# Scores and the own keys' values product in three fp32r passes on split operands

### Which function is being tuned?

```python
q, k, v = x @ Wq.T, x @ Wk.T, x @ Wv.T           # 32 heads of queries, 8 of keys and values, D = 128
q, k = rope(rmsnorm(q)), rope(rmsnorm(k))
k_all = concat([k_cache[block_table], k])        # 512 + 32 keys per sequence
v_all = concat([v_cache[block_table], v])
scores = q @ k_all.T / sqrt(128)                 # cached keys at or beyond cache_seqlens masked
o = softmax(scores) @ v_all
x = x + o @ Wo.T
...                                              # then a gated MLP and two linear layers, each with low-rank adapters
```

### What does the change do?

The queries, the keys of a pair, the own probabilities' block pattern and the own values are each split into a rounded fp32r part (ScalarE) and the remainder (VectorE). The scores become three fp32r passes (low x high, high x high, high x low) over the same two column ranges, and the own keys' product three fp32r passes instead of one fp32 matmul. That product moves from behind the values of the unit's last pair to the second pair of the next unit, after the output projection's head. The own probabilities are normalised by ScalarE instead of VectorE. The pattern `diag` shrinks from 4 x 128 columns to 4, read with zero stride, and the rounded queries have one buffer (remainders two). Room for rounded keys, queries and pattern comes from the last quarter of `b_gu`, which is now loaded after the last `unit_done`; the remainders of the keys have three buffers of a whole unit.

```diff
@@ -162,7 +164,11 @@
         ATT_OUT = 2 * HQH * HID + 4 * HQH * P
         att = ExitStack()
-        sb(att, "pad0", [P, REST_FIRST])
+        sb(att, "pad0", [P, 2 * PRE_GROUPS * F])
+        k_hi = sb(att, "k_hi", [P, KH_BUFS, NPP + 1, PSIZE], F32R)
+        q_hi = sb(att, "q_hi", [P, HKH, P], F32R)
+        own_hi = sb(att, "own_hi", [P, HKH, P], F32R)
+        sb(att, "pad6", [P, 2 * F - KH_BUFS * KEYS - 2 * HKH * P])
         vc0 = sb(att, "vc0", [P, CHUNKS, HKH * D])
         wo_hi = sb(att, "wo_hi", [P, HQH, HID], F32R)
         wo_lo = sb(att, "wo_lo", [P, HQH, HID], F32R)
...
@@ -188,9 +194,23 @@
...
+        vown_hi = sb(att, "vown_hi", [P, 2, D], F32R)
         vc = (vc0, vc1)
         kc = (kc0, kc1, kc2)
         att.close()
+
+        split = ExitStack()
+        sb(split, "pad7", [P, REST_FIRST + 2 * CHUNKS * HKH * D + ATT_OUT])
+        kl0 = sb(split, "kl0", [P, NPP + 1, HKH * PSIZE], F32R)
+        q_lo = sb(split, "q_lo", [P, 2, HKH, P], F32R)
+        sb(split, "pad8", [P, 24])
+        kl1 = sb(split, "kl1", [P, NPP + 1, HKH * PSIZE], F32R)
+        kl2 = sb(split, "kl2", [P, NPP + 1, HKH * PSIZE], F32R)
+        kl = (kl0, kl1, kl2)
+        vown_lo = sb(split, "vown_lo", [P, 2, D], F32R)
+        sb(split, "pad9", [P, 2 * KEYS + 2 * L + HKH * S])
+        own_lo = sb(split, "own_lo", [P, HKH, P], F32R)
+        split.close()
         first = ExitStack()
         xt_hi = sb(first, "xt_hi", [P, TILES, KT, P], F32R)
...
@@ -567,14 +593,17 @@
             lead = -B % K_BUFS
             for b in range(lead):
                 gather(b, 1, (B + b) % K_BUFS)
-            with sp.Fori(0, GROUPS) as g:
+            def load_b_gu(g, m, row):
+                sp.dma_start(b_gu[RANK * m:RANK * m + RANK, g].rearrange("p o w f -> p (o w f)"),
+                             t["b_gu"][bass.ds(row, 1)].rearrange("o p c -> (o p) c")).then_inc(bgu_in, 16)
+
+            with sp.Fori(0, PRE_GROUPS) as g:
                 found = adapters(g * SEQ_PER_GROUP, SEQ_PER_GROUP, 15)
                 for j in range(2 * K_BUFS):
                     gather(2 * K_BUFS * g + lead + j, 1, j % K_BUFS)
                     for m in range(SEQ_PER_GROUP * j // (2 * K_BUFS), SEQ_PER_GROUP * (j + 1) // (2 * K_BUFS)):
-                        sp.dma_start(b_gu[RANK * m:RANK * m + RANK, bass.ds(g, 1)].rearrange("p o w f -> p (o w f)"),
-                                     t["b_gu"][bass.ds(found[m], 1)].rearrange("o p c -> (o p) c")).then_inc(bgu_in, 16)
-            for b in range(lead + 2 * K_BUFS * GROUPS, B):
+                        load_b_gu(bass.ds(g, 1), m, found[m])
+            for b in range(lead + 2 * K_BUFS * PRE_GROUPS, B):
                 gather(b, 1, (B + b) % K_BUFS)
             def load_f(f, j):
...
@@ -593,6 +622,9 @@
                 for j, r in enumerate(adapters(g * SEQ_PER_GROUP, SEQ_PER_GROUP, 15)):
                     sp.dma_start(a_gu_raw[:, bass.ds(g * SEQ_PER_GROUP + j, 1)].rearrange("p o w c -> p (o w c)"),
                                  t["a_gu"][bass.ds(r, 1)].rearrange("o p c -> (o p) c")).then_inc(agu_in, 16)
+            sp.wait_ge(unit_done, UNITS)
+            for m, row in enumerate(adapters(PRE_GROUPS * SEQ_PER_GROUP, SEQ_PER_GROUP, 15)):
+                load_b_gu(slice(PRE_GROUPS, GROUPS), m, row)
             sp.wait_ge(pv_done, HKH * (UNITS - 1))
             load_f(0, 0)
             sp.wait_ge(bgu_in, 16 * B)
...
@@ -718,13 +750,16 @@
                 else:
                     pe.wait_ge(masked, n)
                 if g == 0:
-                    pe.wait_ge(k_in[u % K_BUFS], 16 * (NPP + 1) * (u // K_BUFS + 1))
-                    pe.wait_ge(q_in[u % 2], 16 * (u // 2 + 1))
-                keys = kc[u % K_BUFS]
-                cols = slice(PSIZE * g, PSIZE * g + PSIZE)
-                nc.tensor.matmul(sc[:, SC0:512], q[:, u % 2, g, :], keys[:, 0:NPP // 2, cols], start=True, stop=True)
-                nc.tensor.matmul(sc[:, 512:SC0 + KEYS], q[:, u % 2, g, :], keys[:, NPP // 2:NPP + 1, cols],
-                                 start=True, stop=True).then_inc(scored, 1)
+                    pe.wait_ge(q_lo_made, u + 1)
+                pe.wait_ge(k_lo_made, n + 1)
+                khi = k_hi[:, n % KH_BUFS]
+                klo = kl[u % K_BUFS][:, :, PSIZE * g:PSIZE * g + PSIZE]
+                qhi, qlo = q_hi[:, g, :], q_lo[:, u % 2, g, :]
+                for o, pages in ((sc[:, SC0:512], slice(0, NPP // 2)), (sc[:, 512:SC0 + KEYS], slice(NPP // 2, NPP + 1))):
+                    nc.tensor.matmul(o, qlo, khi[:, pages], start=True, stop=False)
+                    nc.tensor.matmul(o, qhi, khi[:, pages], start=False, stop=False)
+                    last = nc.tensor.matmul(o, qhi, klo[:, pages], start=False, stop=True)
+                last.then_inc(scored, 1)
             def turn_probs(n):
                 u, g = divmod(n, HKH)
...
@@ -755,11 +790,14 @@
                     last = nc.tensor.matmul(o_ps[:, u % 2, g * P:(g + 1) * P], vc[u % 2][:, c, D * g:D * g + D],
                                             pT[:, n % 2, c * P:(c + 1) * P], start=(g == 0 and c == 0), stop=False)
                 last.then_inc(pv_done, 1)
-                if g == HKH - 1:
-                    pe.wait_ge(own_made, u + 1)
-                    pe.wait_ge(vown_in[u % 2], 16 * (u // 2 + 1))
-                    nc.tensor.matmul(o_ps[:, u % 2], vown[:, u % 2], own_diag[:].rearrange("p g c -> p (g c)"),
-                                     start=False, stop=True).then_inc(unit_done, 1)
+
+            def own_values(u):
+                pe.wait_ge(own_lo_made, u + 1)
+                pe.wait_ge(vown_lo_made, u + 1)
+                hi, lo = (o[:].rearrange("p g c -> p (g c)") for o in (own_hi, own_lo))
+                nc.tensor.matmul(o_ps[:, u % 2], vown_lo[:, u % 2], hi, start=False, stop=False)
+                nc.tensor.matmul(o_ps[:, u % 2], vown_hi[:, u % 2], hi, start=False, stop=False)
+                nc.tensor.matmul(o_ps[:, u % 2], vown_hi[:, u % 2], lo, start=False, stop=True).then_inc(unit_done, 1)
             def output(s, h):
                 b = s % 2
...
@@ -789,10 +827,14 @@
                     scores(n + 2)
                 if n >= OUT_LAG:
                     output((n - OUT_LAG) // PAIRS, (n - OUT_LAG) % PAIRS)
+                if n % HKH == 1 and n > HKH:
+                    own_values(n // HKH - 1)
                 values(n)
                 if n + 1 < ALL_PAIRS:
                     turn_probs(n + 1)
             for j in range(ALL_PAIRS - OUT_LAG, ALL_PAIRS):
+                if j == ALL_PAIRS - OUT_LAG + 2:
+                    own_values(UNITS - 1)
                 output(j // PAIRS, j % PAIRS)
...
@@ -1041,6 +1083,35 @@
                 nc.scalar.activation(probs[:, n % 2, 0:KEYS], probs[:, n % 2, 0:KEYS], ACT.Exp, bias=minv[:, n % 2:n % 2 + 1],
                                      scale=-1.0, accum_out=psum_[:, n % 2:n % 2 + 1]).then_inc(exped, 1)
+            def split_q(u):
+                act.wait_ge(q_in[u % 2], 16 * (u // 2 + 1))
+                if u >= 1:
+                    act.wait_ge(scored, HKH * u)
+                nc.scalar.copy(q_hi[:], q[:, u % 2]).then_inc(q_hi_made, 1)
+
+            def split_k(n):
+                u, g = divmod(n, HKH)
+                if g == 0:
+                    act.wait_ge(k_in[u % K_BUFS], 16 * (NPP + 1) * (u // K_BUFS + 1))
+                if n >= KH_BUFS:
+                    act.wait_ge(scored, n - KH_BUFS + 1)
+                nc.scalar.copy(k_hi[:, n % KH_BUFS], kc[u % K_BUFS][:, :, PSIZE * g:PSIZE * g + PSIZE]
+                               ).then_inc(k_hi_made, 1)
+
+            def norm_own(n):
+                act.wait_ge(inverted, n + 1)
+                u, g = divmod(n, HKH)
+                if g == 0 and u >= 1:
+                    act.wait_ge(own_turned, u)
+                nc.scalar.activation(own_probs[:, S * g:S * g + S], probs[:, n % 2, L:KEYS], ACT.Copy,
+                                     scale=rinv[:, n % 2:n % 2 + 1]).then_inc(own_normed, 1)
+
+            def split_own(u):
+                act.wait_ge(own_made, u + 1)
+                nc.scalar.copy(own_hi[:], own_diag[:]).then_inc(own_hi_made, 1)
+                act.wait_ge(vown_in[u % 2], 16 * (u // 2 + 1))
+                nc.scalar.copy(vown_hi[:, u % 2], vown[:, u % 2]).then_inc(own_hi_made, 1)
+
             def read_pt(n):
                 act.wait_ge(probs_turned, n + 1)
                 if n >= 2:
...
@@ -1100,11 +1171,27 @@
                     nc.scalar.activation(minv[:, 0:1], trig[:, 0:1], ACT.Exp)
                 if blk + 1 < len(BLOCK_ORDER) and 3 <= tile < 3 + KT:
                     split_w(blk + 1, tile - 3)
-                if i in (PASSES - 4, PASSES - 3):
-                    exps(i - PASSES + 4)
+                if i == PASSES - 5:
+                    split_q(0)
+                    split_k(0)
+                if i == PASSES - 4:
+                    split_k(1)
+                    exps(0)
+                if i == PASSES - 3:
```

(70 more changed lines are left out.)

### Where does the old version spend its time?

The page is one execution under the profiler, slowest core; times in us unless marked ns, Lnnn a source line. Parts: engine busy times, 40 slices in busy tenths (PEclk is TensorE's granted clock), DMA queues, the critical chain, the costliest instruction groups (busy, mean ns, idle before and its releaser), DMA issues.

```text
span 1478.0 us, 27083 instructions
## 1 busy us (share of the span) xinstructions
PE 1467.7 (99%) x8062; PEld 1235.0 (84%) x8062; DVE 900.2 (61%) x2211; ACT 701.8 (47%) x1556; POOL 549.6 (37%) x567
## 2 busy tenths in 40 slices
PE   8999999999999999999999999999999999999998
PEld 5888888888888888888888888888888888888886
DVE  6798888848766666666677666666663311114753
ACT  5677777746544444444465444444444111113420
POOL 1677777745444434444444444443440000000000
PEclk9999999999999999999999999999999999999999
DMA  7234344598766667666799887887653443230001
GB/s 273 92 108 143 108 143 125 159 320 256 214 192 193 197 195 199 197 198 199 209 290 242 218 220 219 213 217 208 199 160 115 139 130 101 79 107 1 0 0 57
DMA packets 269706, 245.19 MB, mean 166 GB/s; under 512 B 38082, under 2 KB 237010, under 8 KB 266130
## 3 DMA queue, kind: packets, MB, share of 16 engines
q1 hardware_dynamic: 236946, 145.81, 34.7%
q0 software_dynamic: 30912, 88.45, 20.8%
q10 hardware_dynamic: 1728, 9.44, 1.7%
HBM read 210.59 MB, written 27.26 MB: 161 GB/s over the span
## 4 chain that ended last, share of the span: by engine, by line
PE 97%; DVE 1%; ACT 1%; DMA 1%; issue 0%; ACTq 0%
PE o_ps L755 15%; PE sc L726 8%; PE pt_ps L735 7%; PE sc L725 7%; PE mm L697 6%; PE mm L693 6%; PE mm L694 6%; PE out_ps L774 4%; PE out_ps L773 4%; PE out_ps L772 4%; PE o_ps L761 4%; PE bank L843 3%; PE bank L847 3%; PE bank L839 3%; PE bank L853 3%; PE tn L709 2%
## 5 line engine op out<-in xcount | busy, mean ns | idle before, releaser
L1041 ACT ACTIVATE probs<-probs,rows 128x544 f32<-128x544 f32 x256 | 191.9, 750 | 245.1 <-DVE rows L1281 243.8
L755 PEld LDWEIGHTS o_ps<-pT,vc 128*128 128x128 f32 x2048 | 266.2, 191 | 28.4 <-ACT pT L1048 7.4
L1673 POOL DMA_INDIRECT vc<-in_vcache,vrow x256 | 253.1, 989 | 78.2 <-issue 78.2
L755 PE MATMUL o_ps<-pT,vc 128*128 128x128 f32 x2048 | 271.1, 275 | 0.7 <-ACT pT L1048 0.7
L1281 DVE CUSTOM_DVE_ANT_0 probs<-sc,mask 128x544 f32<-128x544 f32 x256 | 185.4, 724 | 139.4 <-PE sc L726 137.4
L1048 ACT COPY pT<-pt_ps 128x512 f32<-128x512 f32 x256 | 149.9, 585 | 149.2 <-PE pt_ps L735 148.6
L1671 POOL DMA_DIRECT2D vown<-v_d x64 | 48.0, 750 | 376.7 <-PE o_ps L761 376.7
L726 PE MATMUL sc<-kc,q 128*128 128x288 f32 x512 | 166.0, 406 | 0.0
L693 PE MATMUL mm<-w_hi,xt_lo 128*128 128x512 f32 x384 | 159.3, 415 | 1.4 <-ACT w_hi L999 1.3
L697 PE MATMUL mm<-w_lo,xt_hi 128*128 128x512 f32 x384 | 152.0, 396 | 2.0 <-DVE w_lo L1230 2.0
L735 PE MATMUL pt_ps<-ident,probs 128*128 128x128 f32 x1024 | 153.6, 273 | 0.0
(11 more groups left out here) (176 smaller groups left out, 2480.5 us busy)
## 6 DMA issues: line engine op xcount, KB each, us to landing
kc<-in_kcache SPq DMA_DIRECT2D x1024, 64.0 KB
q_d<-stage SPq DMA_DIRECT2D x64, 256.0 KB, 2.4
q<-q_d POOLq DMA_DIRECT2D x64, 256.0 KB, 4.5
w_raw<-in_wqkv SPq DMA_DIRECT2D x11, 1024.0 KB, 5.7
wo_raw<-in_wo ACTq DMA_DIRECT2D x8, 1024.0 KB, 7.7
w_f<-in_w_gu SPq DMA_DIRECT2D x11, 512.0 KB, 4.2
b_gu<-in_b_gu SPq DMA_DIRECT2D x32, 172.0 KB, 5.6
a_gu_raw<-b_gu SPq DMA_DIRECT2D x10, 512.0 KB, 5.5
```

Of the source, the lines that this page charges most:

```text
L755: last = nc.tensor.matmul(o_ps[:, u % 2, g * P:(g + 1) * P], vc[u % 2][:, c, D * g:D * g + D], pT[:, n % 2, c * P:(c + 1) * P], start=(g = ...
L1041: nc.scalar.activation(probs[:, n % 2, 0:KEYS], probs[:, n % 2, 0:KEYS], ACT.Exp, bias=minv[:, n % 2:n % 2 + 1], scale=-1.0, accum_out=psu ...
L1673: nc.gpsimd.indirect_dma_start(out=vc[u % 2][:, i, :], out_offset=None, in_=t["vcache"], in_offset=bass.IndirectOffsetOnAxis(ap=vrow[:, u, ...
```

### How long did it take before?

| | before |
|---|---|
| time, median of 3 (lowest to highest) | 1480.44 us (1480.12 to 1482.45) |
| the profiled execution | 1479.79 us, span 1478.0 us |
| TensorE busy, matmul (weight load) | 1467.7 us, 99% (84%) |
| VectorE, ScalarE, GpSimd busy | 61%, 47%, 37% |
| in the stretch 400 to 700 us, inside the attention | TensorE 300.00, VectorE 189.78, ScalarE 145.62, GpSimd 124.44 us; DMA engines 68% busy |
| granted clock of TensorE | full speed in every slice |
| VectorE, 128x512 split of a product (`oT_lo`) | 686 ns |
| `q` load of 256 KB, issue to landing | 4.5 us |

### What happened to the run time?

Slower: a run takes 15.1% more time than it did.

The change made the kernel slower: 1706.74 us (median of 4 runs, 1701.89 to 1709.79) against 1481.45 us, a ratio of 1.1515 with a 95% interval of 1.1483 to 1.1548. The profiled execution had a span of 1707.9 us.

What follows compares the result with a forecast made beforehand. The cached values' transfer, started on the later own-product signal, was to bound the attention stage: 9.5 + 3.5 = 13.0 us a unit, 0.2 to 0.3 above before, about 15 us over 62 units; 1493 us, range 1440 to 1550.

Steps and rivals of the forecast that it cites:

- the size of the loop: Attention stage, one unit: 9.5 us from the own product's signal to the last cached value plus 3.5 us, 13.0 us.
- GpSimd's issue: Issuing the cached values' gathers: starts 0.5 us after the signal and takes 5.8 us from first start to last end.
- the transfer behind it: Cached values' landing after the issue: about 2.9 us, plus 0.3 us for key loads sharing the DMA engines.
- TensorE's work up to the next signal: From the values' first use to the own product's end: one pair (2.77 us) and the own product (0.69), 3.5 us.
- the length of the key transfer: Key loads in the kernel before: took 8.1 us, begun 6 us after the signal; now they begin just before it.
- the saving of TensorE: Attention stage: fp32r scores and own product save 0.85 us a unit, 54 us over 64 units, leaving 11.9 us.
- tight, but not first: VectorE in the attention stage, with the added splits: about 2.9 us of a pair's 3.0 to 3.2 us, not the bound.
- The way to the other side: Values land within 8.4 us of the signal, TensorE never waits, time falls to about 1428 us; chance of faster 0.36.

### Why the direction was right and the time wrong

*The main cause.* The prediction said that the change would be slower because GpSimd starts the cached values' gathers on the signal (the semaphore `unit_done`) of the own keys' product of two units earlier, and this product now comes more than a pair later. That is what happened. With only the order in GpSimd's function changed, so that the gathers wait for the values product that last reads their buffer, the changed kernel took 1448.4 us instead of 1706.7; with only the late product put into the kernel before, that one went from 1481 to 1645.8 us.

*What failed: the size of the loop.* The prediction set a unit to 9.5 us from the signal to the last value plus 3.5 us from there to the next signal, 13.0 us; measured were 16.15 us, and 3.15 us over 63 units are 198 of the 214 us by which the forecast of 1493 us was short. Averaged over the 62 units that wait, the trace has 11.5 us from the signal to the first use of the values and 4.8 us from there to the next signal. Three terms were too small: GpSimd's issue (6.9 us from the signal to the end of the last gather's issue, against the prediction's 0.5 + 5.8 = 6.3), the transfer behind it (4.6 us against 3.2) and TensorE's work up to the next signal (4.8 us against 3.5). (The two means add up to 16.3 us; the 16.15 also have the first unit in them, which does not wait.)

- The issue. The prediction kept the 5.8 us of the kernel before. In 37 of the 62 units the changed kernel takes 6.3 to 7.1 us. The time goes with VectorE's splits: of the 248 gathers of the 62 units 72 occupy GpSimd for more than 1.2 us, 1.44 on average, and every one of the 72 began while VectorE was in a split; of the 176 others, 0.98 us on average, 20 did. In the kernel with the late product and no new splits none of 248 is so long. No run moved the splits away from the gathers, so that they delay them is read from these times and was not tested.
- The transfer. The prediction set it to 2.9 us behind the issue, judged by the query load's landing, and 0.3 us for the key loads that begin at the same time. With the key loads put back to about 6 us after the signal, the time from the end of the issue to the first use fell from 4.6 to 3.7 us, and the kernel took 1616.6 us, 90 us less, part of it by the clock. So the key loads on the shared DMA engines cost some 0.9 us a unit where 0.3 were allowed. The rest of what this term lacks stays open: no row shows when the values landed in the kernel before, since TensorE did not wait for them there. The query load, as a second measure, lands 5.3 us after its issue in the changed kernel and 4.5 us before. The 8.1 us that the prediction called the length of the key transfer are the time in which SyncE issued its sixteen loads; when they landed that row does not say.
- The clock. The 3.5 us of work up to the next signal were taken at full clock, and a wait was priced at its own length. In the changed kernel many waits are also followed by work at half speed. One such stretch, in windows of 1 us of the changed kernel (the window; its length; busy us and instructions of TensorE, its weight loads, VectorE, ScalarE and GpSimd; granted clock; DMA share; GB/s):

```profile
616.00:617.00 1.00, 0.25 (x2) 0.28 (x3) 0.54 (x2) 0.00 (x0) 0.00 (x0) 1.00 0.77 262
617.00:618.00 1.00, 1.00 (x11) 1.00 (x11) 0.00 (x0) 0.00 (x0) 0.00 (x0) 1.00 0.06 16
618.00:619.00 1.00, 1.00 (x7) 1.00 (x6) 0.00 (x0) 0.55 (x2) 0.00 (x0) 0.55 0.05 16
619.00:620.00 1.00, 1.00 (x5) 0.91 (x4) 0.19 (x1) 0.38 (x3) 0.00 (x0) 0.50 0.00 0
620.00:621.00 1.00, 1.00 (x4) 0.80 (x3) 1.00 (x3) 1.00 (x3) 0.00 (x0) 0.50 0.02 8
621.00:622.00 1.00, 1.00 (x6) 0.82 (x5) 1.00 (x3) 0.78 (x3) 0.00 (x0) 0.74 0.20 58
```

TensorE had waited 2.3 us for the values, and from 618 us it runs at 0.5 of its clock, 1.2 instead of 2.4 GHz, until past 621. In its timeline, 613 to 637 us, the 512-column passes show it:

```profile
616.75 1.13 PE L790 MATMUL o_ps<-pT,vc 128*128 128x128 f32 x8 [2.29 <-DMA vc<-in_vcache,vrow]
...
620.00 0.63 PE L811 MATMUL out_ps<-wo_hi,oT_hi 128*128 128x512 f32 x1
620.43 0.63 PE L812 MATMUL out_ps<-wo_lo,oT_hi 128*128 128x512 f32 x1
...
624.18 0.40 PE L811 MATMUL out_ps<-wo_hi,oT_hi 128*128 128x512 f32 x1
624.41 0.40 PE L812 MATMUL out_ps<-wo_lo,oT_hi 128*128 128x512 f32 x1
```

A pass of 512 columns starts 0.43 us behind the last one instead of 0.23. This work lies between the first use of the values and the next signal, so inside the loop: 5.3 us in this unit (616.75 to 622.03) and 3.7 us in the next (633.02 to 636.74), which stayed at full clock. In 42 of the 62 units part of this work ran at half clock, and it took 5.4 us on average; in the other 20 it took 3.7. The Trainium skill, on the page "TensorE: Matmul & The Clock Gate", section "HAM oscillation — how this bites in real kernels", describes a loop whose waits for transfers make the next tile start at the lower clock; this trace agrees in part, with 0.50 granted after a wait of 2.3 us, but not from the start of the work, and not after the next wait, of 2.5 us. With ten useless matmuls ahead of each wait the kernel took 1645.7 us, 61 us less, at a mean clock of 0.994 instead of 0.949.

The parts overlap, since less waiting also means less time at the lower clock; they were not tried together.

*What held: the saving of TensorE.* The prediction took 0.85 us a unit from TensorE, 54 us in all, with 11.9 us left. With the gathers released early a steady unit of the changed kernel takes 11.93 us (gathers of two units start at 607.19 and 619.12 us), against 12.74 before. Of the 54 us only 33 show in the time even then: over the whole stage a unit takes 12.02 us against 12.60, and the first stretch is slower. In this stretch (320 to 400 us), where the output weights are split too, windows of the kernel with the early gathers show VectorE as the one that is full:

```profile
320.00:400.00 80.00, 69.54 (x504) 62.17 (x505) 76.42 (x181) 73.18 (x170) 33.57 (x37) 1.00 0.80 246
400.00:700.00 300.00, 299.96 (x2217) 283.42 (x2216) 277.88 (x662) 257.87 (x605) 140.94 (x150) 1.00 0.75 210
```

Here TensorE idles 10.5 of 80 us, in the kernel before 0.75; from 400 to 700 us it idles no more, with VectorE at 93%. So the prediction's "tight, but not first" held for VectorE's own time with the splits, except at the start; the cost of the splits that the rows do show in the changed kernel lies in GpSimd's issue.

*The way to the other side.* The prediction named a fall to about 1428 us in case the values landed within 8.4 us of the signal. They do not; but with gathers that do not depend on the signal the kernel comes within 21 us of that number.

### What carries over to other kernels?

When an operation is moved later, follow every semaphore it raises: here the move cost TensorE nothing itself, but the same signal freed the buffer of gathers whose values came about 11 us after it, and a resource should be released by its last reader (here the values product), not by a signal further on that happens to imply it. Price such a loop with the transfers that will run beside it after the change, not with those of the trace before: the loads beside them, and the VectorE work beside their issue. And allow for a slower clock behind a new wait of TensorE; here it followed in 42 of 62 units, where the work inside the loop took 5.4 us instead of 3.7.

### What did the runs show of the hardware that was not expected?

After a wait of 2.3 us the granted clock of the next microseconds stayed full until about 618 us and was then half until past 621 us, while a wait of 2.5 us one unit later was followed by full clock throughout; over the stretches of the attention stage the mean granted clock was 0.89 to 0.95. Filling the wait with useless matmuls made the kernel 61 us faster without making the transfer faster.

GpSimd was slower beside VectorE's splits: each of the 72 gathers that occupied it for 1.4 us on average instead of 1.0 began while VectorE was in one, as the gather at 608.97 us did in the split at 608.79.

The last gather of a unit, 256 KB, landed 4.7 to 5.8 us after the start of its issue in the turns shown, with the key loads under way; to its first use the median over the units was 5.6 us, and 4.7 us with the key loads begun later. The Trainium skill, on the page "DMA: Bandwidth & Descriptors", section "Anatomy of one DMA — SWDGE (gpsimd) path", gives about 2.0 us plus the bytes at 436 GB/s for one such transfer, which would be an estimate of 2.6 us here; the measurements are longer, in kernels in which the DMA engines also carry the keys.
